# Row maxima in 14 full tiles, and squares summed by accumulating transfers, in a cross-attention and FFN layer

**Trace summary.** The page is one execution under the profiler, slowest core; times in us unless marked ns, Lnnn a source line. Parts: engine busy times, 40 slices in busy tenths (PEclk is TensorE's granted clock), DMA queues, the critical chain, the costliest instruction groups (busy, mean ns, idle before and its releaser), DMA issues.

```text
span 409.2 us, 5481 instructions
## 1 busy us (share of the span) xinstructions
PE 377.0 (92%) x1942; PEld 193.5 (47%) x1962; DVE 309.4 (76%) x583; ACT 171.6 (42%) x312; POOL 64.0 (16%) x68
## 2 busy tenths in 40 slices
PE   8699999999989999998899999969999789599996
PEld 3446454646364646453344555545444333344342
DVE  1855878688878888856997789989849889799601
ACT  1213135554455545532554455556433552444200
POOL 4300000101010101010121033324222322300000
PEclk9789999999999999998999999999999899699999
DMA  8833862517575752120084000000000000001101
GB/s 238 297 105 74 158 191 79 172 32 169 138 160 152 175 140 74 53 75 2 1 127 80 2 1 2 1 1 2 0 2 0 0 0 2 1 0 54 51 26 53
DMA packets 27144, 29.53 MB, mean 72 GB/s; under 512 B 2598, under 2 KB 22214, under 8 KB 27116
## 3 DMA queue, kind: packets, MB, share of 16 engines
q1 hardware_dynamic: 22512, 22.64, 18.4%
q0 software_dynamic: 4176, 6.29, 9.0%
q10 hardware_dynamic: 428, 0.24, 0.3%
HBM read 23.42 MB, written 1.84 MB: 62 GB/s over the span
## 4 chain that ended last, share of the span: by engine, by line
PE 50%; DVE 21%; issue 8%; DMA 7%; SPq 7%; ACT 5%; POOL 1%; POOLq 0%; ACTq 0%; DVEq 0%
PE bank L1025 12%; PE bank L847 6%; PE bank L919 6%; PE bank L1065 5%; DMA kq_st<-max_sb 4%; PE bank L878 4%; PE bank L812 4%; DVE wqo L745 4%; PE bank L859 3%; PE bank L880 3%; SPq L239 3%; DVE row_max L569 3%; SPq L245 3%; DVE w_hat L624 2%; DVE ec_sb L751 2%
## 5 line engine op out<-in xcount | busy, mean ns | idle before, releaser
L1025 PE MATMUL bank<-q_part,w_sb 128*128 128x384 f16 (+1 forms) x512 | 101.9, 357 | 4.3 <-DVE w_sb L628 3.2
L569 DVE TENSOR_REDUCE row_max<-bank 112x1 f32<-112x375 f32 x128 | 65.3, 543 | 30.8 <-PE bank L859 30.3
L1025 PEld LDWEIGHTS bank<-q_part,w_sb 128*128 128x128 bf16 x512 | 50.1, 99 | 54.5 <-issue 3.6
L425 ACT ACTIVATE ec_sb<-bank 125x448 f32<-125x448 f32 x96 | 50.4, 546 | 45.0 <-PE bank L880 45.0
L353 POOL TENSOR_TENSOR ssq<-ssq,sq_sb 128x384 f32<-128x384 f32 (+1 forms) x30 | 35.8, 1192 | 58.6 <-ACT sq_sb L494 58.2
L878 PE MATMUL bank<-kq_st 98*125 98x448 bf16 x96 | 35.8, 373 | 7.2 <-DMA kq_st<-max_sb 5.2
L859 PE MATMUL bank<-kq_st 106*112 106x375 bf16 x128 | 35.7, 327 | 2.0 <-DVE row_max L569 1.2
L438 ACT ACTIVATE w_scale<-bank 128x512 bf16<-128x512 f32 x48 | 26.3, 595 | 25.9 <-remote 16.6
L880 PE MATMUL bank<-kq_st 106*125 106x448 bf16 x96 | 34.3, 357 | 0.0
L327 POOL TENSOR_TENSOR xo_t<-xo_t,q_rest 128x448 f32<-128x448 f32 x8 | 9.3, 1166 | 142.0 <-DVE q_rest L598 142.0
L847 PE MATMUL bank<-xo_t,wqo 128*128 128x448 f32 x64 | 28.6, 584 | 0.8 <-ACT xo_t L397 0.8
(11 more groups left out here) (90 smaller groups left out, 497.2 us busy)
## 6 DMA issues: line engine op xcount, KB each, us to landing
ec_sb<-ctx_t SPq DMA_DIRECT2D x8, 750.0 KB, 6.9
kq_st<-q_part SPq DMA_DIRECT2D x48, 112.0 KB, 3.1
kq_st<-k_part SPq DMA_DIRECT2D x48, 93.8 KB, 2.8
w_sb<-w_gu POOLq DMA_DIRECT2D x4, 1024.0 KB, 10.9
w_sb<-w_proj POOLq DMA_DIRECT2D x1, 2048.0 KB, 15.6
x_sb<-x SPq DMA_DIRECT2D x7, 256.0 KB, 7.7
out<-wqo SPq DMA_DIRECT2D x7, 256.0 KB, 2.0
wqo<-wq SPq DMA_DIRECT2D x1, 1024.0 KB, 9.8
```

Of the source, the lines that this page charges most:

```text
L425: act.activation(e_v[:, c, g, :], bank[SC[u % 2]][0:KC, 0:RS], ACT.Exp).then_inc(exp_done, 1)
L569: dve.tensor_reduce(row_max[:, h:h + 1], bank[MX[h % 3]][0:S, 0:NKEY], AX_X, ALU.max).then_inc(mx_read, 1)
L1025: last = pe.matmul(bank[to][:, 0:width], w_gu_v[:, j // JM, c, col:col + P], x2t[:, half, c, first:first + width], start=(c == 0 and half ...
```

**Timings so far.**

| what | value |
|---|---|
| measured time, median of 3 | 410.54 us (408.95 to 411.13) |
| profiled execution, its own time | 411.02 us |
| span in the trace | 409.2 us |
| busy: TensorE, VectorE, ScalarE, GpSimd | 377.0, 309.4, 171.6, 64.0 us |
| chain that ended last | PE 50%, DVE 21%, issue 8%, DMA 7%, SyncE's queue 7%, ACT 5% |
| reductions to row maxima, L569 | 128, 543 ns each |
| additions of squares on GpSimd, L353 | 30, 1192 ns each (1.27 us at 512 columns) |
| 142 to 162 us (one attention batch) | TensorE busy 18.82 of 20 us |
| 245 to 270 us (gate and up) | TensorE busy 22.03 of 25 us, VectorE 23.94 |
| 298 to 325 us | TensorE busy 24.38 of 27 us, VectorE 19.87 |
| 325 to 352 us | TensorE busy 21.28 of 27 us, VectorE 23.95 |
| TensorE idle from 218 to 352 us | 12.4 us |
| 16 matmuls of one hidden step with 512 tokens | 3.45 us where they run without a wait |

**Computes.**

```python
# x (8, 112, 512), ctx (8, 375, 512); 16 query heads, 4 key/value heads, head size 32
x = x + xattn(layernorm(x), ctx)        # Q K V, alibi, mask, softmax, @ Wo
# second half, on layernorm(x):
gu = x @ ternary(w_gate_up).T           # groups of 64; hidden size 2048
gate, up = split(gu)
h = silu(gate) * up
hn = h * rsqrt(mean(h * h, axis=-1) + eps)
x = x + hn @ ternary(w_proj).T
```

**Patch.** The 16 heads times 112 queries are 1792 rows, which are cut into 14 tiles of 128 rows. Two of the tiles lie across two key groups and take two matmuls of 64 rows each, so the matmuls remain 16 and the reductions become 14. The transfer of the maxima is issued from ScalarE's queue, after the twelve exponentials of a batch, instead of from SyncE's. The squares go to two running sums, even and odd steps apart; the first two squares of a part are written straight into them, and each of the other 14 is added by an accumulating transfer that GpSimd issues. There are three buffers for squares instead of two. `sum_squares` accumulates over both sums. The first half of the split (`hid_high`) of part 0 comes one step later in ScalarE's order, and the projection of tile 0 waits for 31 hidden steps and that of tile 1 for 32, where all waited for 32.

```diff
-MROWS = 2 * H
+NX = HS // P
+MROWS = 2 * NX
+def additions(part, j):
+    return 16 * ((NJ // 2 - 1) * part + j // 2)
...
+        squares = (sq_sb[:, 0, :], sq_sb[:, 1, :], v_flat[:, 0:N])
+        sums = (ssq[:, :], kp_flat[:, 0:2 * TOK].bitcast(F32))
...
-            def max_to_rows(b):
-                sp.wait_ge(max_copied, b + 1)
-                sp.dma_start(q_st[96:KA_ROWS, b % 2, A_, :], max_sb[:, :]).then_inc(max_in[b % 2], 16)
+            def max_to_rows(b):
+                act.wait_ge(max_copied, b + 1)
+                act.dma_start(q_st[96:KA_ROWS, b % 2, A_, :], max_sb[:, :]).then_inc(max_in[b % 2], 16)
...
-                pool.wait_ge(sq_done, n + 1)
-                if part or j > 1:
-                    pool.wait_ge(acc_done, 15 * part + j - 1)
-                pool.tensor_tensor(to, to, sq_sb[:, j % 2, 0:PART_TOK[part]], ALU.add).then_inc(acc_done, 1)
+                first, width = part * PART_TOK[0], PART_TOK[part]
+                pool.wait_ge(sq_done, 16 * part + j + 1)
+                if part or j > 3:
+                    pool.wait_ge(added[j % 2], additions(part, j - 2))
+                pool.dma_start(sums[j % 2][:, first:first + width], squares[(16 * part + j) % 3][:, 0:width],
+                               accum_op=ALU.add).then_inc(added[j % 2], 16)
...
             def square(part, j):
                 n, width = 16 * part + j, PART_TOK[part]
                 act.wait_ge(h_done, n + 1)
-                if j == 0:
-                    to = ssq[:, 0:width] if part == 0 else ssq[:, PART_TOK[0]:TOK]
+                if j < 2:
+                    to = sums[j][:, part * PART_TOK[0]:part * PART_TOK[0] + width]
                 else:
-                    to = sq_sb[:, j % 2, 0:width]
-                    if part or j > 2:
-                        act.wait_ge(acc_done, 15 * part + j - 2 if j > 2 else 15)
+                    to = squares[n % 3][:, 0:width]
+                    if j > 4:
+                        act.wait_ge(added[(j - 3) % 2], additions(part, j - 3))
+                    elif part and j != 3:
+                        act.wait_ge(added[1 - j // 4], additions(0, NJ - 1 - j // 4))
...
             for n in range(2 * NJ):
                 part, j = n // NJ, n % NJ
                 gate(part, j)
+                if n > NJ + 4:
+                    hid_high(0, n - NJ - 5)
                 if n > 0:
                     square((n - 1) // NJ, (n - 1) % NJ)
...
-                if n > NJ + 3:
-                    hid_high(0, n - NJ - 4)
...
-            def read_max(b, h):
-                dve.wait_ge(mx_done, H * b + h + 1)
-                dve.tensor_reduce(row_max[:, h:h + 1], bank[MX[h % 3]][0:S, 0:NKEY], AX_X, ALU.max).then_inc(mx_read, 1)
+            def read_max(b, i):
+                dve.wait_ge(mx_done, NX * b + i + 1)
+                dve.tensor_reduce(row_max[:, i:i + 1], bank[MX[i % 3]][:, 0:NKEY], AX_X, ALU.max).then_inc(mx_read, 1)
...
-                pe.matmul(bank[MX[h % 3]][0:S, 0:NKEY], q_st[0:KB_ROWS, b % 2, B_, h * S:(h + 1) * S],
-                          k_st[0:KB_ROWS, b % 2, B_, h // R, :], start=True, stop=True).then_inc(mx_done, 1)
+                at = 0
+                while at < P:
+                    g = (i * P + at) // RS
+                    to = min(P, (g + 1) * RS - i * P)
+                    last = pe.matmul(bank[MX[i % 3]][at:to, 0:NKEY], q_st[0:KB_ROWS, b % 2, B_, i * P + at:i * P + to],
+                                     k_st[0:KB_ROWS, b % 2, B_, g, :], start=True, stop=True)
+                    at = to
+                last.then_inc(mx_done, 1)
...
             def sum_squares(part):
-                pe.wait_ge(acc_done, 15 * (part + 1))
+                for i in range(2):
+                    pe.wait_ge(added[i], additions(part, NJ - 2 + i))
+                pe.wait_ge(sq_done, 16 * (part + 1))
                 if part == 0:
                     pe.wait_ge(x2_lo, NT)
                 for i, t in enumerate(PART_TILES[part]):
-                    last = pe.matmul(bank[SUM_BANK][:, i:i + 1], ssq[:, t * P:(t + 1) * P], ones[:, 0:1],
-                                     start=True, stop=True)
+                    for k in range(2):
+                        last = pe.matmul(bank[SUM_BANK][:, i:i + 1], sums[k][:, t * P:(t + 1) * P], ones[:, 0:1],
+                                         start=(k == 0), stop=(k == 1))
...
             def project(t):
...
-                if t > 3:
+                if t < 2:
+                    pe.wait_ge(h_done, 2 * NJ - 1 + t)
+                elif t > 3:
                     pe.wait_ge(y_done, t - 3)
...
-            pe.wait_ge(h_done, 2 * NJ)
             for t in range(NT):
                 project(t)
```

More of the change, by code:

```diff
@@ L90 @@
 Q_STRIPS = {B_: (0, 1, 0), A_: (1, 0, 2)}
-assert NT * P == TOK and NC * KC == NKEY and GU_CH == 4 * KD and sum(PART_TOK) == TOK
+assert NX * P == HS and NT * P == TOK and NC * KC == NKEY and GU_CH == 4 * KD and sum(PART_TOK) == TOK
+def additions(part, j):
+    return 16 * ((NJ // 2 - 1) * part + j // 2)
 def layer(nc, x, ctx_t, mask, wq, wk, wv, wo, w_gu, w_proj, k_rows, q_rows, ident, group_mean, out):
@@ L117, in layer @@
         k_rest = sb("k_rest", [P, NKEY], F32)
-        k_part = sb("k_part", [P, 2, 3, NKEY], BF16)
+        kp_flat = sb("k_part", [P, 2 * 3 * NKEY], BF16)
         q_full = sb("q_full", [P, 2 * HALF], F32)
@@ L121, in layer @@
         qp_flat = sb("q_part", [P, 3 * B * RS], BF16)
[L122 to L125, removed]
+        v_flat = sb("v_sb", [P, 2 * NC * G * DH], F32)
+        row_max = sb("row_max", [P, NX], F32)
+        max_sb = sb("max_sb", [MROWS, P], BF16)
+        neg_max = sb("neg_max", [P, 2, NX], BF16)
         stats = sb("stats", [P, NT, 6], F32)
@@ L147, in layer @@
         q_st = q_flat.rearrange("p (s a n) -> p s a n", s=2, a=2)
+        k_part = kp_flat[:, :].rearrange("p (s i n) -> p s i n", s=2, i=3)
+        v_sb = v_flat[:, :].rearrange("p (s c n) -> p s c n", s=2, c=NC)
         q_part = qp_flat[:, :].rearrange("p (i b n) -> p i b n", i=3, b=B)
@@ L179, in layer @@
         SPREAD_BANK = (6, 7)
-        max_t = bank[MT][0:MROWS, 0:S // 2].bitcast(BF16)
+        max_t = bank[MT][0:MROWS, 0:P // 2].bitcast(BF16)
         x_in = [sem(f"x_in{t}") for t in range(NT)]
+        added = [sem(f"added{i}") for i in range(2)]
         id_in, wq_in, wo_in, wk_in, wv_in, gm_in, rows_in, mask_in = (
@@ L209, in layer @@
                              "x2t_done", "x2_hi", "x2_lo"))
-        gate_done, up_done, silu_done, h_done, sq_done, acc_done, sum_done, mean_sq, rms_done, diag_done, spread_done = (
-            sem(n) for n in ("gate_done", "up_done", "silu_done", "h_done", "sq_done", "acc_done", "sum_done",
+        gate_done, up_done, silu_done, h_done, sq_done, sum_done, mean_sq, rms_done, diag_done, spread_done = (
+            sem(n) for n in ("gate_done", "up_done", "silu_done", "h_done", "sq_done", "sum_done",
                              "mean_sq", "rms_done", "diag_done", "spread_done"))
@@ L275, in _ @@
             stack_q(1, B_, qb_in)
-            max_to_rows(0)
             stack_k(1, A_, ka_in)
@@ L289, in _ @@
                     stack_q(b + 2, B_, qb_in)
-                max_to_rows(b + 1)
                 if b + 2 < B:
@@ L345, in _ @@
                     pool.dma_start(w_pr_v[:, :, :], w_proj.rearrange("(c p) n -> p c n", p=P)).then_inc(w_in[KD], 16)
-            def add_square(part, j):
-                n = 16 * part + j
-                to = ssq[:, 0:PART_TOK[0]] if part == 0 else ssq[:, PART_TOK[0]:TOK]
-                pool.wait_ge(sq_done, n + 1)
-                if part or j > 1:
-                    pool.wait_ge(acc_done, 15 * part + j - 1)
-                pool.tensor_tensor(to, to, sq_sb[:, j % 2, 0:PART_TOK[part]], ALU.add).then_inc(acc_done, 1)
             def invert_rms(part):
@@ L359, in invert_rms, with add_square @@
                     .then_inc(rms_done, 1)
+            def add_square(part, j):
+                first, width = part * PART_TOK[0], PART_TOK[part]
[4 more added lines that the diff above has]
+                               accum_op=ALU.add).then_inc(added[j % 2], 16)
             for j in range(NJ):
@@ L363, in _ @@
                     invert_deviation(WO_AT[j])
-                if j > 1:
+                if j > 2:
                     add_square(0, j - 1)
@@ L367, in _ @@
             invert_rms(0)
-            for j in range(1, NJ):
+            for j in range(2, NJ):
                 add_square(1, j)
@@ L417, in _ @@
             for n in range(R, 2 * R):
+                if n == 6:
+                    max_to_rows(0)
                 scale_q(n)
@@ L466, in _ @@
                         copy_means(10)
+                if b + 1 < B:
+                    max_to_rows(b + 1)
                 if b in END_MEANS:
@@ L512, in _ @@
                     double_abs(MEANS_AT[n + 1])
-                if n > NJ + 3:
-                    hid_high(0, n - NJ - 4)
             square(1, NJ - 1)
```

(52 more changed lines are left out.)

**Effect.** The edit saved 4.3% of the run time.

The changed kernel takes 391.49 us (median of 4, 390.62 to 392.99) against 409.75 us before (median of 4, 406.31 to 411.13): a ratio of 0.957, 95% interval 0.950 to 0.964. It is faster by 18.3 us. The forecast was 394 us.

A forecast was written before the change was run, and what follows sets the result against it. TensorE was taken to bound most of attention, VectorE the gate and up part from about 298 us on, and the second sum of squares the tail. 410.5 - 7 (attention) - 9 (gate and up) - 1 (tail) = about 394 us, range 387 to 403.

The forecast's parts named there:

- Attention, 6 us forecast for the earlier issue of the maxima: Batch boundaries in attention: maxima's transfer issued by ScalarE at about 150.9 instead of 153.12 us; seven at 0.8 us give 6.
- One microsecond for the two reductions fewer per batch: Attention: two reductions of 543 ns fewer per batch shorten VectorE's queue, but TensorE still does 16 matmuls; 1 us gained.
- VectorE lengthened by the additions, 7.7 us from two lines and 3 us for the rest: Gate and up: GpSimd's additions slow VectorE; product L624 and clamp L606 lose 7.7 us, other lines and earlier steps perhaps 3.
- VectorE as the pace from 298 us on: Gate and up: VectorE sets the pace from about 298 us, as TensorE is busy only 21.28 of 27 us there.
- Nine microseconds in gate and up: Gate and up: gain capped by TensorE's idle time, 12 us, with TensorE's 3.45 us a step near; 9 us taken.
- Tail, 1 us gained forecast: Tail: last addition as a 3 us transfer against 1.27 us roughly cancels the projection's one-step earlier start; 1 us gained.
- The slower side: Accumulating transfers taking 10 us or more, or their issue slowing VectorE, make both sums late; near 420 us, chance 0.07.

**Why the forecast of 394 us held, and which steps of it missed.**

The change took 18.3 us off the median (409.75 to 391.49), and about 17 were forecast. In the two profiled executions, 20.0 us apart, most of it lies in two places. The main cause is in the gate and up part, which fell from 133.0 to 121.1 us. VectorE's chain set its pace there, and it was relieved of GpSimd's arithmetic beside it and of a late Silu on ScalarE; the same 179 instructions of VectorE took 113.5 us before and 95.1 after. With ScalarE's order left as before, all the rest of the change, GpSimd's transfers included, still brought that part to 122.4 us; with the new order alone in the kernel before it was 128.4 us; and with only the additions given back to GpSimd, 125.0 us. The two overlap, so neither has a share of its own. The second cause is the earlier issue of the maxima, which alone made attention (from the first transposition of maxima to the last) 6.8 us shorter.

That GpSimd's arithmetic by itself slows the kernel is shown by an addition put behind every transfer, on data that nothing reads: the kernel took 406.5 us instead of 391.5, the gate and up part 131.6 us, and VectorE was busy 117.6 us there. Each of these additions came on top of an issue, so this is more than what the additions cost in the kernel before.

The total is nearer than its terms: gate and up gave 3 us more than forecast and the start, ahead of attention, 3 us more (in part scatter), the tail 4 us less. That these partly offset each other was luck.

- **Attention, 6 us forecast for the earlier issue of the maxima: right.** The reason given was that the transfer waited 2.3 us in SyncE's queue behind stacking transfers and that TensorE then waited for it. With this issue alone moved to ScalarE, the kernel before took 404.1 us instead of 409.6, and attention was 6.8 us shorter; with it moved back in the changed kernel, attention was 5.0 us longer. In the changed kernel ScalarE's queue began the issue 0.03 us after the copy.
- **One microsecond for the two reductions fewer per batch: about right in attention, too small in all.** On top of the earlier issue the 14 tiles made attention 1.0 us shorter (141.35 to 140.31), though two profiles of the same attention code differ by 1.7 us (148.1 and 149.8), and some 2 us came before it, where the first maxima are made.
- **VectorE lengthened by the additions, 7.7 us from two lines and 3 us for the rest: mechanism right, size too small.** The estimate took the two lines with the clearest rows. All of them together had lost 18.4 us. The timeline of the kernel before has it next to an instruction that is not lengthened:

```profile
318.16 1.27 POOL L353 TENSOR_TENSOR ssq<-ssq,sq_sb 128x512 f32<-128x512 f32 x1 [3.93 <-ACT sq_sb L494]
318.21 0.55 DVE L745 TENSOR_TENSOR wqo<-bank,kq_st 128x384 f32<-128x384 f32 x1
318.67 1.17 DVE L751 TENSOR_TENSOR kq_st<-wqo,kq_st 128x384 f16<-128x384 f32 x1
...
320.52 1.26 POOL L353 TENSOR_TENSOR ssq<-ssq,sq_sb 128x512 f32<-128x512 f32 x1 [1.09 <-ACT sq_sb L494]
320.57 1.77 DVE L624 TENSOR_TENSOR w_hat<-w_hat,w_sign 128x1024 bf16<-128x1024 bf16 x1
```

  The product at 320.57 us takes 1.77 us instead of 0.68 beside an addition of 1.26 us. The subtraction at 318.67 takes 1.17 us where it takes 0.55 in the changed kernel. The Trainium skill, SBUF — State Buffer, section SBUF: two separate sides, says that GpSimd and VectorE share one pair of ports under an exclusive lock, and that an instruction of VectorE takes part in it with two inputs in SBUF, against an instruction of GpSimd that reads SBUF, or in a 2-port mode. The trace agrees: 0.05 + 1.77 us is close to 1.26 + 0.68 us, one after the other, while the scaling at 318.21, with one input in PSUM, took its usual 0.55 us wholly beside an addition, and the hidden product, also with one input in PSUM, 689 ns before and after. The clamp has one input and was lengthened too (0.42 to 1.50 us); the trace doesn't show in which mode it ran.
- **VectorE as the pace from 298 us on: read from the wrong row.** TensorE's 21.28 of 27 us are those of 325 to 352 us. From 298 to 325 TensorE was busy 24.38 us and VectorE 19.87, neither of them full, and VectorE already filled 23.94 of 25 us from 245 to 270. In that stretch the hidden products waited 4.3 us for TensorE and 2.3 us for ScalarE's Silu, which is told below.
- **Nine microseconds in gate and up: right in what bounds it, low by 3 us.** The forecast capped the gain with TensorE's idle time, 12 us, and took 9. The gain was 11.9 us, the whole cap: TensorE was busy 121.2 of 122 us afterwards. The other 6.5 us of VectorE's 18.4 did not shorten the part.
- **The step that was not seen: ScalarE's order.** Before, the f16 copy of a scaled tile stood between VectorE's scaling and the next Silu. In part 1, VectorE waited 0.61 us in most steps for the Silu, 5.3 us in all. The later place of the copy, alone in the kernel before, gave 403.4 us instead of 409.8: 4.6 us in gate and up, and 2.7 in the tail. In that tail the second sum began 2.7 us after the last hidden product instead of 5.2, and the granted clock stayed at 1.00. The two reliefs overlap: with the new order alone TensorE was already busy 124.7 of the 129 us, which leaves little for the other. So in the changed kernel, going back to GpSimd's additions cost only 2.9 us (394.3; 3.9 in gate and up, while the tail became 2.0 shorter) and going back to the old order 4.4 us (395.9), of which 1.3 in gate and up. GpSimd's additions with the new order gave 128.4 us in the kernel before and 125.0 us in the changed one; whether the third buffer, the second sum or the different timing makes these 3.4 us wasn't tried.
- **Tail, 1 us gained forecast: wrong, 3.0 us were lost.** The forecast let a transfer of 3 us and the earlier start of the projection cancel, and in size they did: the second sum of squares began 5.2 us after the last hidden product both before and after. But before, it was not the last addition that held the sum, for that had ended at 354.65 us; it was eleven projection matmuls ahead of it, 0.43 us apart at a granted clock of 0.50, after TensorE had stood still for 4.4 us:

```profile
352.22 4.90 PE L1065 MATMUL bank<-w_sb,kq_st 128*128 128x512 bf16 x11 [4.37 <-DVE ec_sb L721]
...
356.91 1.20 PE L1035 MATMUL bank<-ones,ssq 128*128 128x1 f32 x8
...
357.97 2.32 PE L1065 MATMUL bank<-w_sb,kq_st 128*128 128x512 bf16 x10
```

  After, it was the transfers. The last additions to one sum are two in series, and TensorE stood still for 3.4 us ahead of the sum. The chain of the kernel after, from 328 to 341 us:

```profile
325.70 4.18 DMA k_part<-v_sb
...
330.41 3.28 DMA k_part<-sq_sb
333.69 0.25 issue
333.94 2.29 PE bank L1063 x16
336.23 3.47 PE bank L1096 x10
339.69 0.91 PE bank L1074 x8
340.60 0.02 issue
340.62 0.70 DVE wqo L764
```

  What the forecast put at nothing lies behind that. The sum over two tiles takes 16 matmuls in 2.3 us where it was 8 in 1.2, and the ten projection matmuls behind it, which ran mostly 0.43 us apart instead of 0.22, took 3.5 us where it was 2.3: the granted clock was 0.74 on average from 333.9 to 340.6 us, after the standstill, and 0.95 in the same stretch before. Between the end of the last hidden product and the first scaling of part 1 this made 11.9 us of 10.1. Another 1.2 us lie between the issue of the last store and the end of the program: 3.6 us in every profile with the accumulating transfers, 2.9 with GpSimd's additions in the changed kernel, 2.4 in the kernel before; why was not tried. With GpSimd's additions into the two sums, the second sum began 2.3 us after the last hidden product instead of 5.2, and the tail was 2.0 us shorter than with transfers, though the granted clock was only 0.59 over the 8.3 us from the sum to the first scaling of part 1.

- **The slower side**, transfers of 10 us or more, did not come: the accumulating transfers landed in 3.0 to 3.7 us by the profile's medians, and two hidden steps lie between additions to one sum.

**What to carry to other kernels.**

Look at one VectorE line's mean in a stretch where GpSimd works and in one where it doesn't; if they differ, GpSimd's work costs VectorE time whatever data it touches (here up to 1.09 us for an addition of 1.26, and 18.4 us over some 30 additions), and may be better given to a transfer or another engine where VectorE sets the pace. Then look for the floor of the next engine, because reliefs of one loop need not add: here 10.6 us (everything but ScalarE's order) and 4.6 us (that order) made 11.9. Keep a chain of accumulating transfers away from a sum that the end waits for, and issue a small urgent transfer from a queue that has nothing in front of it.

**What the runs showed of the hardware that was not expected.**

- Which instruction is lengthened depends on where the addition falls, and by how much on what is left of the addition when it starts. With 1.21 us left, the clamp went from 0.42 to 1.50 us and the product from 0.68 to 1.77, both by 1.08 or 1.09 us; with 0.93 us left (an instruction of the quantization at 239.08 us in the kernel before) it was 0.80 us, with 0.76 us left (the subtraction at 318.67) 0.62 us. With the order changed it was the sign extraction, 0.42 to 1.49.
- Issuing the accumulating transfer also occupies GpSimd, for 0.85 to 0.91 us in 24 of the 28 and up to 1.40 in the others, but costs VectorE far less. The sign extraction beside such an issue took 0.57 instead of 0.42 us:

```profile
307.57 0.90 POOL L366 DMA_DIRECT2D ssq<-sq_sb  x1 [3.70 <-ACT sq_sb L513]
307.82 0.57 DVE L628 TENSOR_SCALAR w_sign<-w_sb 128x1024 uint16<-128x1024 uint16 x1
```

- GpSimd's addition right behind an issue did more harm than an addition alone: 0.69 us became 2.27, an increase of 1.6 us for 1.24 us of work, and the whole kernel lost 15.0 us to 28 such additions. Why the excess arises was not separated.
